# A hybrid layer stack on one core: attention's preparation transposes raw rows, scales them in the copies, and hands over in 512-token chunks

### What does this kernel compute?

```python
x = x + ffn(_layernorm(x))                 # called twice, with the same weights
# inside ffn:
h = _rms(x, n1_w)
q = _rms(heads(wq), qn_w); k = _rms(heads(wk), kn_w); v = heads(wv)   # 16 heads of 8
scores = einsum('bhqd,bhkd->bhqk', q, k) * HD ** (-0.5)
scores = where(causal, scores, -inf)
attn = softmax(scores, axis=-1)
ao = einsum('bhqk,bhkd->bhqd', attn, v) ... @ wo.T
x = x + ao                                  # then routed experts on _rms(x, n2_w)
```

### What was edited?

**Raw rows.** `X` itself is transposed, as soon as the residual stream is complete. The mean is taken out through the weights instead: one matmul of a matrix of ones with `fw` gives its column sums, and `w_vector` subtracts them, divided by 128. The token's scale (`rrms`) is applied in ACT's two copies out of PSUM. The 16 `center_and_scale` into `SQ` are gone. The scales are made per batch (`dve_scales`), batch 0's inside the layer before, and the sums of the last product of A are split by batch. In B, PE transposes chunks 0 and 1 between `output(1)` and `output(2)`.

**Chunks.** `q_k_squares` and `q_k_normed` work on 4 tiles; the norm weights of q are applied in the `high` copy (`scale=fqc`) and in the rest.

**Shift sums.** ACT squares the transposed q (`QQ`), DVE multiplies the transposed q and k (`QK`), and PE sums each over the 8 rows of a head with a 128 x 16 matrix of ones, `heads_of`, in float32 with 512 columns: 2 matmuls a chunk. ACT takes the root, DVE one instruction for the maximum.

**Order.** SP stores a batch's `MT` last (batch 0), loads group 0 alone, waits for it, loads group 1, and stores batch 1 before group 2. POOL no longer takes third parts; DVE takes them all, and the `mid` of batch 1 too. Attention still follows the preparation of both batches on PE and ACT.

The diff, cut to its core:

```diff
 def a_vector:
-            v.wait_ge(psum_full, 34)
-            v.tensor_tensor(OT[:], SQ[:], PS[:, 0:4, :]..., ALU.mult).then_inc(psum_read, 1)
-            v.tensor_tensor(X[:], X[:], OT[:], ALU.add).then_inc(x_ready, 1)
-            dve_stats(v, link, range(TILES))
+            for b in range(B):
+                v.wait_ge(psum_full, 35 + b)
+                v.tensor_tensor(OT[:, tb], SQ[:, tb], PS[:, 2 * b:2 * b + 2, :]..., ALU.mult).then_inc(psum_read, 1)
+            for b in range(B):
+                v.wait_ge(psum_read, 35 + b)
+                v.tensor_tensor(X[:, tb], X[:, tb], OT[:, tb], ALU.add).then_inc(x_raw, 1)
+            v.wait_ge(x_raw, B)
+            v.nop().then_inc(x_ready, 1)
+            dve_stats(v, link, range(TB))
+            dve_scales(v, link, ans, 0, range(TB, TB + 4), range(TB + 4, TILES))
+def dve_scales(v, link, ans, b, first=(), second=()):
+            v.tensor_scalar(stat[:, tb], mv[:, tb, 1], LN_EPS, None, ALU.add).then_inc(to_act, 1)
+            for t in first:
+                link.open(v.bn_stats(bst[:, t], X[:, t]))
+            ans.wait()
+            link(v.reciprocal(rstd[:, tb], stat[:, tb]))
+            link(v.tensor_tensor(var[:, tb], mv[:, tb, 1], rstd[:, tb], ALU.mult))
+            link(v.tensor_tensor(var[:, tb], var[:, tb], rstd[:, tb], ALU.mult))
+            v.tensor_scalar(stat[:, tb], var[:, tb], F_EPS, None, ALU.add).then_inc(to_act, 1)
+            for t in second:
+                link.open(v.bn_stats(bst[:, t], X[:, t]))
+            ans.wait()
+            link(v.reciprocal(rrms[:, tb], stat[:, tb]))
+            v.tensor_tensor(rrms[:, tb], rrms[:, tb], rstd[:, tb], ALU.mult).then_inc(scale_ready, 1)
 def a_tensor:
+            pe.wait_ge(fw_ready, 1)
+            pe.matmul(PS[:, MEAN_BANK, 0:3 * D], ones[:], fw[:, 0:3 * D], start=True, stop=True).then_inc(psum_full, 1)
 def w_vector:
+            (4 small instructions for fqc and heads_of)
+            v.wait_ge(psum_full, 33)
+            v.scalar_tensor_tensor(out=fw[:, 0:3 * D], in0=PS[:, MEAN_BANK, 0:3 * D], scalar=-1.0 / D,
+                                   in1=fw[:, 0:3 * D], op0=ALU.mult, op1=ALU.add).then_inc(fw_ready, 1)
 def b_tensor:
-            for c in range(NCH):
+            for c in range(NCH // B):
                 output(c)
+            banks.all_read()
+            for g in range(NCH // B):
+                pe.wait_ge(values_added, g + 1)
+                pe_transpose_x(pe, banks, g)
+            for c in range(NCH // B, NCH):
+                output(c)
 def b_vector:
             stats(NCH - 3)
+            dve_scales(v, link, ans, 0)
             b_unbind(v, link, NCH - 1)
 def f_scalar:
-            act_sqrt(act, ask, stat[:])
-            act_sqrt(act, ask, stat[:])
-            act_ht(act, reads)
+            act_ht(act, reads, range(NCH // B))
+            for _ in range(2):
+                act_sqrt(act, ask, stat[:, 0:TB])
+            act_ht(act, reads, range(NCH // B, NCH))
             for t in range(TILES):
+                if t % TB == 0:
+                    act.wait_ge(scale_ready, rep * B + t // TB + 1)
                 k = reads.next()
-                act.activation(QKS[:, t, :], PS[:, k, 0:2 * D], ACT.Square)
-                act.activation(QKV[:, t, :], PS[:, k, 0:3 * D], ACT.Copy).then_inc(psum_read, 1)
-                if t == TB + TPC - 1:
-                    act_sqrt(act, ask, qst[:, 0:TB])
+                act.activation(QKS[:, t, :], PS[:, k, 0:2 * D], ACT.Square, scale=rrms[:, t:t + 1])
+                act.activation(QKV[:, t, :], PS[:, k, 0:3 * D], ACT.Copy, scale=rrms[:, t:t + 1]).then_inc(psum_read, 1)
+                if t in (1, 3):
+                    act_sqrt(act, ask, stat[:, TB:2 * TB])
+                if t == TPC + 1:
+                    chunk_root(0)
+                if t == TB + TPC:
+                    chunk_root(1)
+            high(0); high(1); mid(0); mid(1); roots(0); roots(1); chunk_root(2); chunk_root(3)
+            high(2); high(3); roots(2); roots(3)
+            # high(c): k copy, q copy (scale=fqc), then Square of q into QQ[c]
+            # roots(c): act.activation(RR[:, c % 2], PS[0:H, k, :], ACT.Sqrt, scale=float(HD))
 def f_tensor:
+                for c in chunks:
+                    pe.wait_ge(qk_normed, rep * NCH + c + 1)
                     (8 transposes of k and q)
-                pe.wait_ge(shifts_ready, rep * B + b + 1)
-                        last = pe.transpose(PS[0:H, k, i * P:(i + 1) * P], qst2[:, c * TPC + i, 0:H], ident[:])
+                pe.wait_ge(q_squared, rep * NCH + NCH // B * (b + 1))
+                pe.wait_ge(psum_read, base + NCH + TILES + SUMS * b + 2 * NCH // B)
+                for c in chunks:
+                    for terms in (QQ[c], QK[c]):
+                        k = banks.take()
+                        pe.matmul(PS[0:H, k, :], heads_of[:], terms, start=True, stop=True).then_inc(psum_full, 1)
 def f_vector (new order of its preparation):
+            dve_scales(v, link, ans, 1)
+            q_k_squares(0); q_k_normed(0); q_k_squares(1); q_k_normed(1)
+            rest(0); products(0); rest(1); products(1)
+            thirds(0); shifts(0); thirds(1); shifts(1)
+            q_k_squares(2); q_k_squares(3); q_k_normed(2); q_k_normed(3)
+            rest(2); products(2); rest(3); products(3); shifts(2); shifts(3)
+            for c in (2, 3):
+                v.tensor_copy(QP[1][:, :, c * CH:(c + 1) * CH], QR[c % 2][:]).then_inc(part_mid, 1)
+                thirds(c)
+            # q_k_normed(c): reciprocal, one tensor_tensor. rest(c): 512 columns of k, 512 of q, out of PSUM
+            # products(c): QK[c] = PS (k) x QP[0] (q), 512 columns. shifts(c): one scalar_tensor_tensor into MT
 def f_sync:
+            stores(0)                       # parts 0, 1, 2, then MT
+            loads(0)
+            sp.wait_ge(stack_loaded[0], LOADS * (rep * NG + 1))
+            loads(1)
+            stores(1)                       # part 0, MT, parts 1, 2
+            for it in range(2, B * NG):
+                loads(it)
 def f_gpsimd:
-            for c in range(NCH // B):
-                third(pool, c).then_inc(third_parts, 1)
```

More of the change, by code:

```diff
@@ L1151, in f_sync, with stores @@
             first = FIRST_RESULT[nth] + NCH + TILES
[L1152 removed]
+            def stores(b):
                 ts = slice(b * S, (b + 1) * S)
[L1154 to L1156 removed]
+                done = rep * NCH + NCH // B * (b + 1)
                 for part in range(3):
@@ L1406, in q_root @@
-            def q_root(b):
-                act_sqrt(act, ask, qst[:, b * TB:(b + 1) * TB, H:2 * H])
-            def high(c):
-                for n in range(2):
-                    k = reads.next()
-                    act.activation(QP[0][:, n, c * CH:(c + 1) * CH], PS[:, k, :], ACT.Copy).then_inc(part_high, 1)
+                scale = rrms[:, t:t + 1]
+                act.activation(QKS[:, t, :], PS[:, k, 0:2 * D], ACT.Square, scale=scale)
+                act.activation(QKV[:, t, :], PS[:, k, 0:3 * D], ACT.Copy, scale=scale).then_inc(psum_read, 1)
@@ new lines, in bank, with rest @@
+            def bank(c, n):
+                return (sums + SUMS * (c // 2) + 2 * (c % 2) + 1 - n) % 8
+            def rest(c):
+                cs = slice(c * CH, (c + 1) * CH)
+                v.wait_ge(part_high, 2 * (rep * NCH + c) + 1)
+                v.tensor_tensor(QR[c % 2][:, 1], PS[:, bank(c, 1), :], QP[0][:, 1, cs],
+                                ALU.subtract).then_inc(rest_ready, 1)
+                v.wait_ge(part_high, 2 * (rep * NCH + c) + 2)
+                v.scalar_tensor_tensor(out=QR[c % 2][:, 0], in0=PS[:, bank(c, 0), :], scalar=fqc[:, 0:1],
+                                       in1=QP[0][:, 0, cs], op0=ALU.mult, op1=ALU.subtract).then_inc(rest_ready, 1)
@@ new lines, in products, with thirds, shifts @@
+            def products(c):
+                v.tensor_tensor(QK[c], PS[:, bank(c, 1), :], QP[0][:, 0, c * CH:(c + 1) * CH],
+                                ALU.mult).then_inc(psum_read, 2)
+            def thirds(c):
+                v.wait_ge(part_mid, rep * NCH + c + 1)
+                v.wait_ge(rest_ready, 2 * (rep * NCH + c + 1))
+                third(v, c).then_inc(parts_ready, 1)
+            def shifts(c):
+                at = sums + SUMS * (c // 2) + 4 + 2 * (c % 2) + 1
+                v.wait_ge(roots_ready, rep * NCH + c + 1)
+                v.wait_ge(psum_full, at + 1)
+                v.scalar_tensor_tensor(out=MT[:, c * CH:(c + 1) * CH], in0=RR[:, c % 2], scalar=-SHIFT,
+                                       in1=PS[0:H, at % 8, :], op0=ALU.add, op1=ALU.max).then_inc(psum_read, 1)
```

264 lines of the change are left out of this document (143 added, 121 removed).

### What does the profiler show before the change?

How to read it: one execution, slowest core, us unless ns; L and a number is a source line. 1 busy time by engine, 2 the same in 40 slices (tenths; PEclk the granted TensorE clock), 3 DMA queues, 4 the chain that set the end, 5 groups by cost and what they waited for, 6 DMA issues and landing times.

```text
span 1184.3 us, 11869 instructions
## 1 busy us (share of the span) xinstructions
PE 672.9 (57%) x4014; PEld 332.9 (28%) x4014; DVE 839.5 (71%) x1482; ACT 532.2 (45%) x880; POOL 336.1 (28%) x294
## 2 busy tenths in 40 slices
PE   4991004000004015398997899772263989978997
PEld 2450004000004013222223565521242222225655
DVE  5899998888889975956576722479959666767212
ACT  3424013333330005499996333262044999963331
POOL 1240760000005111357564000017603575650000
PEclk9985555555555567599999899995575899997999
DMA  2250078300000010414120000000005141200001
GB/s 93 71 143 1 2 156 170 92 1 18 18 1 18 0 36 0 153 37 160 31 55 1 1 1 1 1 0 1 0 0 148 42 154 36 55 1 1 1 1 36
DMA packets 30260, 51.29 MB, mean 43 GB/s; under 512 B 4344, under 2 KB 13816, under 8 KB 29176
## 3 DMA queue, kind: packets, MB, share of 16 engines
q1 hardware_dynamic: 29432, 49.75, 15.5%
q10 hardware_dynamic: 768, 0.79, 0.3%
HBM read 21.02 MB, written 16.92 MB: 32 GB/s over the span
## 4 chain that ended last, share of the span: by engine, by line
DVE 47%; PE 24%; ACT 14%; issue 11%; DMA 1%; POOL 1%; ACTq 1%; SPq 0%; POOLq 0%; DVEq 0%
ACT PX L1446 11%; PE PS L1331 6%; PE PS L1309 5%; PE PS L1351 4%; DVE S L818 3%; DVE D L814 3%; DVE P L815 3%; DVE P L811 3%; PE PS L1290 3%; DVE mag L1032 2%; DVE RP L833 2%; DVE PRR L832 1%; PE PS L433 1%; DVE CUM L1047 1%; PE PS L1272 1%
## 5 line engine op out<-in xcount | busy, mean ns | idle before, releaser
L1446 ACT ACTIVATE PX<-PS 128x1024 f32<-128x1024 f32 (+1 forms) x320 | 267.9, 1023 | 10.9 <-PE PS L1272 10.9
L1225 POOL TENSOR_TENSOR PX<-PX,maskf 128x256 f32<-128x256 f32 (+1 forms) x192 | 173.4, 929 | 123.5 <-ACT PX L1446 123.1
L1290 PE MATMUL PS<-PX,VA 128*32 128x512 f32 (+3 forms) x1536 | 165.6, 501 | 22.3 <-POOL PX L1225 14.6
L1618 DVE SCALAR_TENSOR_TENSOR X<-PS,wts,X 128x96 f32<-128x96 f32 x128 | 38.4, 315 | 118.2 <-PE PS L1351 103.9
L1272 PE MATMUL PS<-QS,KS 64*128 64x512 bf16 (+3 forms) x768 | 107.7, 338 | 16.0 <-issue 10.6
L1555 DVE RECIPROCAL DEN<-DEN 128x512 f32<-128x512 f32 x32 | 107.3, 3353 | 1.1
L592 PE MATMUL PS<-awout,V 64*128 64x128 f32 x64 | 13.3, 422 | 159.6 <-DVE vss L821 159.6
L689 ACT ACTIVATE P<-S,AC 128x16 f32<-128x16 f32 x128 | 41.3, 322 | 114.4 <-DVE S L818 114.4
L948 POOL TENSOR_TENSOR PRQ<-PA,LQK 128x2048 f32<-128x2048 f32 (+7 forms) x8 | 20.8, 2608 | 200.4 <-DMA WS<-S 183.2
L1553 DVE LOAD_MASK_SELECT DEN<-PS x32 | 0.4, 14 | 104.3 <-PE PS L1290 93.9
L1272 PEld LDWEIGHTS PS<-QS,KS 64*128 64x128 bf16 x768 | 30.4, 94 | 154.5 <-ACT PX L1446 110.4
(11 more groups left out here) (264 smaller groups left out, 1527.7 us busy)
## 6 DMA issues: line engine op xcount, KB each, us to landing
QS<-qs_d SPq DMA_DIRECT2D x32, 196.0 KB
qs_d<-QP SPq DMA_DIRECT2D x24, 256.0 KB, 4.0
ks_d<-QP SPq DMA_DIRECT2D x24, 256.0 KB, 4.2
KS<-ks_d SPq DMA_DIRECT2D x32, 192.0 KB
K<-LQK SPq DMA_DIRECT2D x16, 256.0 KB
W<-WS SPq DMA_DIRECT2D x16, 256.0 KB, 4.4
qkv_d<-CY SPq DMA_DIRECT2D x3, 1024.0 KB, 4.0
LQK<-qkv_d SPq DMA_DIRECT2D x8, 256.0 KB, 4.8
```

The source lines that it names most:

```text
L1225: pool.tensor_tensor(block, block, bcast(maskf[:], 1, 2 * halves), ALU.mult).then_inc(probs_masked, 1)
L1290: last = pe.matmul(PS[32 * h:32 * h + 32, SCORES_BANKS + qc, c0:CH], VA[b][:, kt, h, :], px[:, i % 2, at:at + CH - c0], start=(kt == 0), s ...
L1446: act.activation(tile(PX[u % PDEPTH][:]), tile(PS[:, k:k + 2, :]), ACT.Exp).then_inc(probs_ready, 1)
```

### How long did it take before?

| what | value |
|---|---|
| median of 3 runs (range) | 1184.97 us (1181.06 to 1186.6) |
| the profiled execution | 1186.17 us |
| its span in the trace | 1184.3 us |
| mean granted PE clock | 0.766 of full |
| busy share of the span: PE, DVE, ACT, POOL | 57%, 71%, 45%, 28% |
| first F layer: `X` complete, first score matmul | 440.08 us, 502.34 us |
| second F layer: `X` and its statistics complete, first score matmul | 864.9 us, 917.89 us |

### Did it help?

The edit saved 1.6% of the run time.

| kernel | median (range), us | ratio to before, 95% interval |
|---|---|---|
| before | 1185.76 (1181.06 to 1186.6) | |
| after | 1166.03 (1165.51 to 1166.84) | 0.9842 [0.9815, 0.9869] |

What follows compares the result with a forecast made beforehand. No engine bounds the whole, the preparation stage before attention does. Gains of 14.1 us in the first F layer and 9.2 in the second sum to 23.3, from 1186.17 to 1162.9, said as 1162.5; range 1153 to 1174.

Steps and rivals of the forecast that it cites:

- End of A to `scale_ready(0)`: First F layer: `X` complete at 439.2, batch 0's scale at 447.0, with two `tensor_scalar` waiting 1.3 and 1.2 beside memsets.
- To T: Batch 0's scale until the second chunk is normalised (T): ACT sets the pace at 0.64 per tile, T at 459.5.
- T to the start: Second chunk normalised until the first score matmul: 28.7 us, with 5.5 for each group of four head-sum matmuls.
- DMAs hidden: Before attention: group 0's load issued near T + 15.5, PE could start at T + 22.5, hidden by 6 us.
- B's end: Layer B and second preparation: scales ahead of `b_unbind(3)` cost 2.4, yet the second start comes 9.2 us earlier.
- `w_vector` for nothing: In A, about 2 us of added `w_vector` work fits a gap of DVE; up to 0.5 if short.
- PE warm throughout: Rival: four groups of head matmuls at 3.5 instead of 5.5, 8 us less, 1154.5; chance 0.12.
- cold throughout: Rival: PE at its low clock in head matmuls and in both layers' tiles, 1175; chance 0.2.
- DMA sets the start: Rival: stores and loads set attention's start, so batch 0's gain is all chunks give, 1165; chance 0.08.
- Dear head sums: Rival: 16 head-sum matmuls cost more than counted, break-even 2.8 us each, 1196 at 3.45; chance 0.03.
- No effect: Rival: B's 2.4, A's gap and the handovers eat the gain, needing 17 us of them; chance 0.02.

Runs made afterwards that it cites:

- control: The changed kernel once more with nothing edited, as reference for the runs beside it: 1165.61 us, ratio to before 0.9833.
- e3: Changed kernel with POOL's memsets waiting for the scale of batch 1 in the first F layer: 1163.97 us, ratio to before 0.9815.
- e1: Changed kernel without the token's per-partition scale in ACT's two copies, so q, k and v are unscaled: 1161.05 us, ratio to before 0.9797.
- e4: Changed kernel with SP's old order, loads of all groups ahead of batch 1's stores: 1165.11 us, ratio to before 0.9813.
- e2: Changed kernel with squares, products and head sums in bfloat16 instead of float32: 1158.19 us, ratio to before 0.9761.
- e6: Changed kernel with batch 0's scale chain in layer B moved behind `b_unbind` and the sum of chunk 2: 1163.1 us, ratio to before 0.9797.
- e7: Changed kernel plus unread float32 512-column matmuls on PE, three before each chunk's transposes, two before head sums: 1163.93 us, ratio to before 0.9801.
- e9: Changed kernel with bfloat16 head sums, later memsets, scales behind `b_unbind`, plus unread 256-column matmuls around head sums: 1153.26 us, ratio to before 0.9728.

### Why was the prediction right, and where not?

It was right in sign and in mechanism, and in size to some 15%: the medians gained 19.7 us where 23.3 were summed and 22.5 said. By its own steps, against the control, whose A ran like that of before:

- **End of A to `scale_ready(0)`.** `X` complete at 439.1 (forecast 439.2), the scale at 446.3 (447.0). The two waits beside memsets are there and e3 takes them away: 1.08 and 1.69 over the 0.17 of a free one (1.3 and 1.2 forecast). From the first `tensor_scalar` to the scale it is 4.7, the 2.2 of the chain and the 2.5 of the waits: the 1.6 of statistics lay in the waits. (The forecast's own terms add to 447.8, not 447.0.)
- **To T.** Here the sum failed: T at 460.9 instead of 459.5, 14.6 behind the scale instead of 12.5. The step as it was put is "ACT sets the pace: 0.64 per tile". ACT did set it, but rows 8 show a copy with a constant scale, and the change gives it a per-partition one: 0.82, 13 tiles, 2.3 us. The term was mis-sized, in both layers; without the operand e1 has the 12.5 forecast.
- **T to the start.** 28.8 in the control (28.7), 28.1 in the execution shown above, 27.5 in both second layers. The head sums, the one unseen operation, took 6.17 and 5.29 in the first layer and 4.96 and 4.98 in the second (5.5 each forecast), between the 3.5 and 6.9 of the two clocks.
- **DMAs hidden.** Loads issued at T + 15.0 (T + 15.5), landed at least 7.2 before PE starts, 6.7 in the execution shown above (6). e4 shows that SP's order has no effect here; e2 shows how near this cover is.
- **B's end.** B is 2.3 longer in the control, from the statistics of its input to the first `tensor_scalar` of batch 1's scale (104.28 instead of 102.01), 2.4 forecast, and e6 takes it away. But that moment to T is 15.6 and not 12.6: tile 0 starts 1.1 behind it, PE is at its lower clock and ACT waits 0.28 again for the second tile, and the tiles' 0.18 each count here too. T to the start is 1.2 shorter than forecast. Together 7.5 earlier instead of 9.2 in the control, 8.2 in the execution above.
- **`w_vector` for nothing.** DVE's product `PRR` follows its copy of `vss` by 4.30 after and 4.29 before: the gap took all of it.
- **What was not in the sum.** Behind each start the kernel is shorter, by 1.0 and 1.5, in the control by 0.8 and 1.4. 0.6 of the control's first lies ahead of the 27th `exp` (22.7 behind the start, 23.3 before), where PE now starts attention at its higher clock. Of the second, 1.4 lies behind the last `exp` of the layer (127.1 to the end instead of 128.5), in the expert part. The rest was not followed.

The control's account: 12.65 at the first start, 7.45 in B and the second preparation, 0.8 and 1.4 behind the starts, 22.3 in its span, against 14.1 + 9.2 = 23.3. Two gains smaller than summed and two left out nearly cancel, which is luck. So is part of the 22.3: the control's profiled execution is the shortest of its four (1163.89, median 1165.61), and that of before lay 1.2 above its median. The medians of the control's set differ by 19.6.

No run takes out the raw rows, the 512-token chunks or the shift sums on PE one by one. What each of them gives is read from the steps above and not measured by itself.

Of the rivals, PE warm throughout (1154.5) and cold throughout (1175) are both out: the groups lie between the two prices, and e7 shows what warm would be, 3.59. DMA sets the start (1165) gave nearly the time measured by a wrong mechanism: the loads had landed 6.7 to 7.2 before the start, PE is released by DVE, and in e4 their order does not move the start. Dear head sums did not come: 1.24 to 1.54 each, against a break-even of 2.8. No effect is out.

### What carries over to other kernels?

When an edit folds a scaling into a copy, price the copy with the operand that it will have, not by a row of the same shape without it: 0.18 us a tile became 3.8 us at the second start. Sum a path in steps and compare each step with the profile after, against a second execution too, since a right total can hold two errors. And a small chain that must be put somewhere belongs in a wait that its engine has anyway, and not ahead of the work that others wait for: e6 moved it there and B became 2.0 us shorter.

### What was not expected of the hardware?

- Two ACT copies a tile, of 256 and 384 float32, are 0.18 us slower together with a per-partition scale than with a constant (0.82 against 0.64).
- A 512-column sum by head with 16 weight columns takes 1.24 to 1.54 in float32 and 0.26 to 0.47 in bfloat16: a group of four 4.96 to 6.17 against 1.02 to 1.87.
- A bfloat16 memset of 1.8 us on POOL holds a DVE `tensor_scalar` of 8 elements (1.86 instead of 0.17). A `tensor_tensor` of the same size beside the next such memset took 0.17, and 8 `bn_stats` beside the first took 1.64, where e3 has 1.65 without one. The four `bn_stats` that started behind the held `tensor_scalar` ended with it (1.20 to 1.78 each instead of 0.28).
- In e9 PE went from its full clock at 483.61 to half by 488.37, over idle pieces of 0.3 to 1.0. The control, with similar pieces and float32 head sums before them, stayed at the full clock in its first layer (V matmuls 1.06 for 8) but not in its second (1.79 for 8, granted 0.50 from 901 to 903). What decides it was not tested.
